# Query, key and value projections two pairs further ahead, and batch 2's pooling weights built in the attention stage

### Which function is being tuned?

```python
# 1. token pooling, 750 -> 375
h = gelu(gelu(x @ W1 + b1) @ W2 + b2)            # 128 -> 512 -> 512
imp = sigmoid(h @ W3 + b3) + 1e-5
cs = cumsum(imp / imp.sum() * 375)
Xnew = Wt(cs).T @ x                              # Wt: overlap of each token's interval with each cell
# 2. attention, 8 heads of 64, causal, distance bias
xn = layernorm(layernorm(Xnew)) * gamma + beta
q, k, v = (3-tap filter over tokens of w @ xn.T for each)
h = Xnew + softmax(q k.T * scale + bias, causal) v @ wout.T
# 3. feed-forward: shared network + 16 experts, each on the 375 tokens it scores highest
probs = softmax(layernorm(h) @ gate_w)
h = h + shared(layernorm(h)) + routed(top-k of probs)
```

### What was edited?

Four things change, and what is computed stays the same.

- Projections: body -1 projects pairs 0, 1 and 2 of batch 0 instead of pair 0 alone. Body b then projects pair 3 of batch b at step 0, and pairs 0, 1 and 2 of batch b + 1 at steps 2, 4 and 6; before, it was pairs 1, 2, 3 of batch b and pair 0 of batch b + 1. The value projections and transposes move likewise.
- The pooling weights of batch 2 (cell maxima on GpSimd, overlaps on VectorE, weights on ScalarE) are built in body -1 of stage two instead of in stage one.
- The normalised tokens of batch b + 2 are transposed and copied at step 4 of body b instead of step 7, and split by VectorE at step 5 instead of at step 0 of the next body.
- The waits that guard G1 and G2 follow the new order. The sigmoid of the last twelve batches moves from step 7 to step 6 of body -1, and the transpose of their cumulated sums from step 6 to step 7 of body 0.

```diff
--- before.py
+++ after.py
@@ -462,8 +462,6 @@
                     for k in range(TT_):
                         cell_max(pool, m, k)
                     normalise(pool, m)
-                for k in range(TT_):
-                    cell_max(pool, READY, k)
 
             @block.tensor
             def _(pe):
@@ -612,9 +610,6 @@
                     if 21 <= g < 24:
                         cell_weight(act, 1, 2 * (g - 21))
                         cell_weight(act, 1, 2 * (g - 21) + 1)
-                    if 27 <= g < 30:
-                        cell_weight(act, 2, 2 * (g - 27))
-                        cell_weight(act, 2, 2 * (g - 27) + 1)
                     if g in (23, 27):
                         take_n2T(act, (g - 23) // 4, bank[6])
                     gelu2(g, p, (0, 1))
@@ -733,13 +728,8 @@
                         cell_overlap(dve, 1, 2 * (g - 20) + 1)
                     if g in (23, 27):
                         split_n2T(dve, (g - 23) // 4)
-                    if g == 23:
-                        take_cs(dve, 2)
                     if g == 24:
                         take_pooled(dve, 1, bank[6])
-                    if 26 <= g < 29:
-                        cell_overlap(dve, 2, 2 * (g - 26))
-                        cell_overlap(dve, 2, 2 * (g - 26) + 1)
                 weigh(2 * B - 1, 3, B // 2 - 1)
                 copy_z(B // 2 - 1)
 
@@ -831,16 +821,11 @@
 
                 return READY <= m < B
 
-            def weights_ahead(m):
-
-                return READY < m < B
-
             block = two.enter_context(nc.Block())
 
-            def next_pair(b, h):
-
-                n = 4 * b + h // 2 + 1
-                return n // 4, n % 4
+            def projection_step(b, h):
+
+                return h + 2 if isinstance(b, int) and b == -1 else h
 
             def bodies(eng, body):
 
@@ -880,6 +865,11 @@
             def pair_before(b, c, back):
 
                 return b + (c - back) // 4, (c - back) % 4
+
+            def value_step(b, h):
+
+                p = projection_step(b, h)
+                return (b, 3) if p == 1 else (b + 1, (p - 3) // 2) if p < HEADS else (-1, 0)
 
             PARTS = ((2,), (1, 0))
             ORDER = ((2, 0), (2, 1)), ((1, 0), (0, 0), (1, 1), (0, 1))
@@ -943,9 +933,9 @@
                         else:
 
                             wait(pe, s_v, 4 * m + c - 1)
-                            if c == 2:
-                                wait(pe, s_pc, m - 1)
-                            if c == 1:
+                            if c == 0:
+                                wait(pe, s_pc, m - 2)
+                            if c == 3:
                                 wait(pe, s_lm, 2 * (m - 1))
                         for n_, (a, x_) in enumerate(PASSES):
                             last = nc.tensor.matmul(g[:, :XE], WQKT[:, a, n, c * 128:(c + 1) * 128], xnThl[:, u, x_],
@@ -969,8 +959,10 @@
                     last.then_inc(s_vtp, 1)
 
                 def pool_tokens(m):
-                    wait(pe, s_xh, 2 * m)
+                    wait(pe, s_xn, m)
                     wait(pe, s_tt, m - 3)
+                    if m == READY + 1:
+                        pe.wait_ge(s_csT, 2)
                     pool_with_weights(pe, m, G2)
 
                 def transpose_tokens(src, done):
@@ -984,14 +976,18 @@
                         c, part = h // 2, h % 2
                         if valid(b):
                             scores(b, c, part)
+                        if h == 0 and valid(b):
+                            project_qk(b, 3, u)
                         if (b, h) == (0, 0):
                             pe.wait_ge(s_pad, 4)
-                        m, d = next_pair(b, h)
-                        if part == 0 and valid(m):
-                            project_qk(m, d, m % 2)
+                        p = projection_step(b, h)
+                        if p in (2, 4, 6) and valid(b + 1):
+                            project_qk(b + 1, p // 2 - 1, v_)
+                        m, d = value_step(b, h)
                         if part == 1:
-                            if valid(b):
-                                transpose_v(b, c)
+                            n, e = (m, d - 1) if d else (m - 1, 3)
+                            if valid(n):
+                                transpose_v(n, e)
                             if valid(m):
                                 project_v(m, d, m % 2)
                         m, d = pair_before(b, c, 1)
@@ -1005,7 +1001,7 @@
                         if h == 1 and valid(b - 2):
                             m = b - 2
 
-                            pe.wait_ge(s_v, min(4 * b + 1, 4 * B))
+                            pe.wait_ge(s_v, min(4 * b + 3, 4 * B))
                             pe.wait_ge(s_lf, 3 * m + 3)
                             for t in range(NT):
                                 last = nc.tensor.transpose(G1[:E, t * PT_:(t + 1) * PT_], row[:, t, C:ROW],
@@ -1022,28 +1018,26 @@
                                                             OT[:, c_, t * PT_:(t + 1) * PT_], WOT[:, c_],
                                                             start=(c_ == 0), stop=(c_ == DC - 1))
                             last.then_inc(s_wo, 1)
-                        if (b, h) == (0, 6):
-                            pe.wait_ge(s_lnd, LN * READY + 1)
+                        if h == 4 and ahead(b + 2):
+                            wait(pe, s_g, LN * (b - 1) + 1)
+                            transpose_n2(pe, b + 2, G2)
+                        if (b, h) == (0, 7):
+                            pe.wait_ge(s_xh, 2 * (READY + 1))
                             transpose_cs(pe, B - HEAD, G2, s_zsum, s_cp)
                         if h == 6 and valid(b - 1):
                             m = b - 1
                             pe.wait_ge(s_gp, 4 * (m + 1))
-                            pe.wait_ge(s_g, LN * m + 1)
+                            pe.wait_ge(s_xh, cap(2 * (b + 3), 2 * B))
                             transpose_tokens(row, s_ttp)
                         if h == 7 and valid(b - 1):
                             m = b - 1
                             pe.wait_ge(s_tt, m + 1)
-                            pe.wait_ge(s_v, min(4 * b + 4, 4 * B))
+                            pe.wait_ge(s_v, min(4 * (b + 1) + 2, 4 * B))
                             wait(pe, s_pc, cap(m, B))
                             for t in range(NT):
                                 last = nc.tensor.matmul(G1[:PT_, t * E:(t + 1) * E], tT[:, t * PT_:(t + 1) * PT_],
                                                         gate[:], start=True, stop=True)
                             last.then_inc(s_lp, 1)
-                        if h == 7 and ahead(b + 2):
-                            if b == 0:
-                                pe.wait_ge(s_csT, 2)
-                            wait(pe, s_tt, b)
-                            transpose_n2(pe, b + 2, G2)
 
                 bodies(pe, body)
 
@@ -1078,16 +1072,19 @@
                 def body(b, u):
                     for h in range(HEADS):
                         c, part = h // 2, h % 2
-                        m, d = next_pair(b, h)
-                        if part == 0 and valid(m):
+                        p = projection_step(b, h)
+                        m, d = (b, 3) if p == 0 else (b + 1, p // 2 - 1)
+                        if p in (0, 2, 4, 6) and valid(m):
                             first_tap(m, d, 0)
                             first_tap(m, d, 1)
                         if part == 1:
-                            if valid(b):
-                                act.wait_ge(s_vtp, 4 * b + c + 1)
-
-                                wait(act, s_pv, 4 * (b - 2) + c + 1)
-                                nc.scalar.copy(V[:, b % 2, :, c * 128:(c + 1) * 128],
+                            m, d = value_step(b, h)
+                            n, e = (m, d - 1) if d else (m - 1, 3)
+                            if valid(n):
+                                act.wait_ge(s_vtp, 4 * n + e + 1)
+
+                                wait(act, s_pv, 4 * (n - 2) + e + 1)
+                                nc.scalar.copy(V[:, n % 2, :, e * 128:(e + 1) * 128],
                                                G1[:PT_, :NT * 128].rearrange("p (t d) -> p t d", d=128)
                                                ).then_inc(s_v, 1)
                             if valid(m):
@@ -1105,11 +1102,11 @@
                             copy_probs(m, d, 0)
 
                         m, k = (b + 3, h - 3) if h else (b + 2, TT_ - 1)
-                        if h not in (1, 2) and weights_ahead(m):
+                        if h not in (1, 2) and ahead(m):
                             cell_weight(act, m, k)
-                        if h == 7 and ahead(b + 2):
+                        if h == 4 and ahead(b + 2):
                             take_n2T(act, b + 2, G2)
-                        if (b, h) == (-1, 7):
+                        if (b, h) == (-1, 6):
```

(12 more changed lines are left out.)

### What did one profiled run look like?

One profiled execution on the slowest core, in us unless ns is written; L12 is line 12 of the kernel. 1 busy time (PEld: TensorE's weight loads), 2 busy tenths in 40 slices (PEclk: granted clock), 3 DMA queues, 4 the chain that ended last, 5 costly groups with the idle time before them and its releaser, 6 DMA issues. The chain is left out here.

```text
span 1347.6 us, 23186 instructions
## 1 busy us (share of the span) xinstructions
PE 1189.7 (88%) x7812; PEld 998.9 (74%) x7812; DVE 896.3 (67%) x2614; ACT 730.7 (54%) x1845; POOL 406.7 (30%) x379
## 2 busy tenths in 40 slices
PE   6999999999978999999999999999985998767663
PEld 6999999999966777777767777777763767555552
DVE  5656566656667988888898888897873888211210
ACT  2444534344457877778877777787871442222220
POOL 5000001302021444323244423231111001688885
PEclk9999999999989999999999999999996999987777
DMA  5100000000010000000000000000002000445452
GB/s 138 32 13 25 12 24 13 20 16 13 1 36 1 22 20 11 26 26 26 25 19 14 20 26 25 25 12 10 14 14 55 24 23 10 106 90 88 82 88 30
DMA packets 91800, 42.94 MB, mean 32 GB/s; under 512 B 31066, under 2 KB 88007, under 8 KB 91687
## 3 DMA queue, kind: packets, MB, share of 16 engines
q1 hardware_dynamic: 67207, 33.49, 9.2%
q0 software_dynamic: 23808, 6.69, 3.9%
q10 hardware_dynamic: 672, 1.31, 0.3%
HBM read 28.22 MB, written 9.65 MB: 28 GB/s over the span
## 5 line engine op out<-in xcount | busy, mean ns | idle before, releaser
L487 PE MATMUL bank<-h1hl,W2hl 128*128 128x376 f32 x1536 | 278.9, 337 | 2.6 <-DVE h1hl L643 2.6
L487 PEld LDWEIGHTS bank<-h1hl,W2hl 128*128 128x128 f32 x1536 | 265.2, 190 | 7.3 <-issue 4.3
L1057 ACT ACTIVATE P<-P,nmax 125x375 f32<-125x375 f32 (+2 forms) x384 | 189.8, 503 | 1.4 <-DVE nmax L1185 1.4
L587 ACT ACTIVATE h<-bank,b2c 128x375 f32<-128x375 f32 x128 | 73.8, 576 | 209.2 <-PE bank L487 209.2
L226 POOL TENSOR_SCALAR cellmax<-grid,csb 125x375 f32<-125x375 f32 x96 | 122.9, 1291 | 209.1 <-DVE csb L219 134.7
L1185 DVE CUSTOM_DVE_ANT_0 P<-bank,nbias 125x375 f32<-125x375 f32 (+2 forms) x384 | 138.9, 411 | 2.4 <-PE bank L898 2.2
L1067 ACT COPY PT<-bank 128x500 f32<-128x500 f32 (+1 forms) x256 | 127.5, 551 | 3.6 <-DVE OT L1199 2.6
L898 PE MATMUL bank<-QK 64*125 64x375 f32 (+2 forms) x768 | 117.7, 411 | 2.1 <-DVE nmax L1185 0.9
L911 PE MATMUL bank<-ident,P 125*128 125x125 f32 x768 | 111.3, 272 | 3.8 <-ACT P L1057 3.6
L1075 ACT ACTIVATE tap<-bank,qkd 128x375 f32<-128x375 f32 x128 | 68.8, 572 | 78.0 <-PE bank L951 77.8
L1651 ACT ACTIVATE hE<-bank,EB 128x375 f32<-128x375 f32 x64 | 36.8, 575 | 134.2 <-PE bank L1600 131.6
(11 more groups left out here) (209 smaller groups left out, 2302.0 us busy)
## 6 DMA issues: line engine op xcount, KB each, us to landing
X<-in_x_dram SPq DMA_DIRECT2D x31, 375.0 KB
EW<-in_L_ffn_w_dram SPq DMA_DIRECT2D x32, 256.0 KB
token_table<-row SPq DMA_DIRECT2D x16, 210.9 KB
tTall<-tT SPq DMA_DIRECT2D x16, 187.5 KB, 2.5
out_dram<-oS SPq DMA_DIRECT2D x16, 187.5 KB
tTall<-in_L_tok_W_dram ACTq DMA_DIRECT2D x1, 1024.0 KB, 8.9
EB<-in_L_ffn_b_dram SPq DMA_DIRECT2D x16, 62.5 KB
tok<-token_table,ids POOLq DMA_INDIRECT x48
```

Source lines behind the costliest of these rows:

```text
L487: last = nc.tensor.matmul(bank[4 + m % 2][:, :NE], W2hl[:, a, k, m * 128:(m + 1) * 128], h1hl[:, p, b, k], start=(k == 0 and n == 0), stop ...
L1057: nc.scalar.activation(P[:, 2 * r + q, SEG[i]:SEG[i] + w], P[:, 2 * r + q, SEG[i]:SEG[i] + w], ACT.Exp, bias=nmax[:, 2 * r + q, i:i + 1], ...
```

### How fast was the old version?

| what | value |
|---|---|
| median of 3 runs | 1348.55 us (1347.01 to 1349.37) |
| profiled execution: time, span | 1349.37 us, 1347.6 us |
| busy over the span | TensorE 88%, its weight loads 74%, VectorE 67%, ScalarE 54%, GpSimd 30% |
| TensorE busy, 300 to 365 us (stage one) | 65.00 of 65 us, granted clock 1.00 |
| TensorE busy, 365 to 385 us | 16.25 of 20 us, granted clock 0.84 |
| TensorE busy, 385 to 425 us (body 0) | 33.97 of 40 us, granted clock 0.91 |
| TensorE busy, 600 to 700 us (steady) | 94.53 of 100 us, granted clock 1.00 |
| VectorE, ScalarE busy, 600 to 700 us | 87.08, 78.77 of 100 us |
| TensorE busy, 1000 to 1040 us (drain) | 21.24 of 40 us, granted clock 0.76 |

### What was expected?

Stage two was taken as TensorE-bound in steady bodies, with its first body a chain of dependences. Head +18, steady bodies -10.5, last body -2, body 0 -1: +4.5 us, 1353 us, range 1343 to 1363.

### Faster or slower?

Run time went up by 0.78%.

The changed kernel takes 1358.7 us (median of 4, 1357.0 to 1360.63) against 1348.44 us before (median of 4, three of them those of the table ahead); the ratio is 1.0078, 95% interval 1.0058 to 1.0096. It is 10.3 us slower. The span of the profiled execution grows from 1347.6 to 1357.8 us.

What follows compares the result with a forecast made beforehand.

Steps and rivals of the forecast that it cites:

- The two extra pairs, about 16 us up to the first score maximum: Body -1 of stage two: each further pair adds about 6.4 us, plus 1.5 us for values' transpose and copy: 16 us.
- Batch 2's weights, about 2 us more: Body -1: six cell maxima, 1.23 us each on GpSimd, put the last overlap ahead of the first score maximum: +2 us.
- Body 0 wins 1 us, its projections being ready: Body 0 of stage two: with its projections ready, it wins about 1 us.
- The steady bodies win 0.8 us each, 10.5 us in all: Steady bodies: token copies leaving the body's end shorten waits for ScalarE's first tap, 0.8 us per body: -10.5 us over 13.
- Projecting further ahead wins nothing in the steady bodies: Steady bodies: the bank reuse behind the wait stays, so projecting further ahead wins nothing else there.
- The end wins 2 us: Last scored body: it loses two pairs' projections, most of which turns into waiting for the exponentials: -2 us.

### Why the direction was right and the size too small

The main cause of the measured 10.3 us (1348.44 to 1358.7 us, clear of the noise: ratio 1.0058 to 1.0096) is the chain at the start of stage two. Projecting and filtering two more pairs before the first scores, alone in the kernel before, cost 12.9 us of time, and put the first score maximum 16.07 us later. The steady bodies and the end gave back less than this. The forecast was 4.5 us: the loss at the start was larger and the gain in the steady bodies smaller than forecast, and the gain at the end larger. That the last miss made up part of the others is luck.

**The two extra pairs, about 16 us up to the first score maximum: right.** A pair was expected to take 6.4 us, and 1.5 us more for the values' transpose and copy. Measured were 8.45 us a pair, with TensorE idle 2.05 us for the value taps and 2.26 us for QK, the filtered queries and keys. One engine waits for another at each link: projection, ScalarE's tap, VectorE's two taps for Q and two for K, value projection, tap, two taps. The two pairs make 16.07 us alone. TensorE's half clock, below, is about 1.35 us of each 8.45.

**Batch 2's weights, about 2 us more: right in kind, a little small.** In the changed kernel the sixth cell maximum is ready at about 403.2 us, and the sixth overlap (403.28 us) stands before the first score maximum (403.81 us) in VectorE's queue. With these weights back in stage one the output projection of batch 0 came 2.8 us earlier after the first projection; of this 0.55 us stand in the first pair already (6.10 against 5.55 us), whose matmuls ran at a lower clock in the one trace. The medians differ by 5.6 us. Alone in the kernel before the same move cost 6.0 us by the medians and 4.9 us up to that output projection, since body -1 was too short there to hide 7.21 us of cell maxima.

**Body 0 wins 1 us, its projections being ready: wrong.** From the first score maximum to the output projection of batch 0 the changed kernel takes 59.35 us, before 58.69. With only the projections moved it is 60.94 us: +2.25 us, nothing won; the changed kernel shows less of it, as the tokens transposed early win 1.1 us here by themselves (57.58 us). What the prediction left out is TensorE's clock: of the 2.25 us, 2.24 stand between the values' transpose of step 1 and the end of the pooling matmuls, where the same instructions take 7.19 instead of 4.95 us. Stretches of the kernel before, and then of the changed one (stretch, its length, then busy us and instructions of TensorE, its weight loads, VectorE, ScalarE, GpSimd, then the granted clock, DMA share, GB/s):

```profile
379.00:389.00 10.00, 8.14 (x26) 5.25 (x25) 6.62 (x14) 6.36 (x8) 0.00 (x0) 0.50 0.26 79
393.00:409.00 16.00, 11.11 (x75) 8.32 (x75) 14.80 (x43) 10.27 (x30) 7.87 (x8) 1.00 0.08 25
```

```profile
385.00:393.00 8.00, 3.69 (x13) 2.75 (x12) 4.42 (x8) 2.61 (x5) 3.03 (x3) 0.50 0.19 55
393.00:401.00 8.00, 5.51 (x16) 3.49 (x16) 4.13 (x8) 3.01 (x6) 2.45 (x2) 0.50 0.00 0
379.00:413.00 34.00, 21.13 (x71) 16.42 (x70) 20.80 (x45) 17.14 (x36) 7.54 (x6) 0.50 0.08 24
```

From 379 us on both kernels are at a granted clock of 0.50, the lower level of 1.2 GHz. Before, that lasted until 389 us, and it was 1.00 from 393 to 409. In the changed kernel TensorE is idle between the links of the chain, and 0.50 stays until 413 us, into the dense pooling matmuls. So body 0 starts at half clock: these matmuls take 5.76 us instead of 4.09. Timelines, before and changed:

```profile
390.27 4.09 PE L252 MATMUL bank<-X,Wt 125*125 125x128 f32 x36
```

```profile
409.59 5.76 PE L252 MATMUL bank<-X,Wt 125*125 125x128 f32 x36
```

With 22 extra matmuls in the gaps of body -1 the clock stood at 1.00 from 385 to 393 us, a pair took 7.10 us, and batch 0's output projection came 3.0 us earlier after the first projection. The Trainium skill, in "TensorE: Matmul & The Clock Gate", section "What's actually happening", says that a hardware monitor switches the array between 1.2 and 2.4 GHz by how busy it has recently been; this pair of runs agrees, 0.50 without and 1.00 with the extra work in the same stretch. The clock adds to the chain and isn't its main part: with the extra matmuls the chain ran at full clock until about 393 us, body 0's first two steps at half clock again, and that kernel is still 8.6 us slower than before by the medians.

**The steady bodies win 0.8 us each, 10.5 us in all: the step that failed.** The mechanism was right: with the early transpose of the tokens as the only change, VectorE's 15.0 us of waits for the first tap and TensorE's 13.8 us for QK vanished, and the kernel took 1340.83 us, 8.7 us less. But the body went from 39.79 to 39.35 us, 0.44 us, in this run as in the changed kernel: 5.3 us in twelve bodies. The rest came back as smaller waits. TensorE's timeline in a body of the kernel before, from step 6 to step 1 of the next body:

```profile
612.49 0.27 PE L917 MATMUL bank<-ident,precw 125*128 125x125 f32 x1
612.86 0.90 PE L898 MATMUL bank<-QK 64*125 64x375 f32 x4
614.03 1.28 PE L951 MATMUL bank<-xnThl,WQKT 128*128 128x378 f32 x6 [0.27 <-DVE VT L1214]
615.28 0.86 PE L911 MATMUL bank<-ident,P 125*128 125x125 f32 x6
616.06 0.33 PE L917 MATMUL bank<-ident,precw 125*128 125x125 f32 x1
...
620.85 0.73 PE L1039 MATMUL bank<-gate,tT 128*125 128x16 f32 x6
621.43 0.52 PE L286 MATMUL bank<-ident,n 125*128 125x125 f32 x3
621.88 0.90 PE L898 MATMUL bank<-QK 64*125 64x375 f32 x4
622.70 1.32 PE L951 MATMUL bank<-xnThl,WQKT 128*128 128x378 f32 x6
623.86 0.80 PE L911 MATMUL bank<-ident,P 125*128 125x125 f32 x6
624.51 0.33 PE L917 MATMUL bank<-ident,precw 125*128 125x125 f32 x1
...
626.19 0.91 PE L898 MATMUL bank<-QK 64*125 64x250 f32 x8
628.18 0.56 PE L967 MATMUL bank<-ident,VT 128*125 128x128 f32 x3 [1.09 <-DVE QK L1237]
```

and of the changed kernel, from step 5 on, with two rows of VectorE (DVE):

```profile
628.03 0.54 PE L286 MATMUL bank<-ident,n 125*128 125x125 f32 x3
628.50 0.91 PE L888 MATMUL bank<-QK 64*125 64x250 f32 x8
...
631.04 0.27 PE L907 MATMUL bank<-ident,precw 125*128 125x125 f32 x1
631.24 0.90 PE L888 MATMUL bank<-QK 64*125 64x375 f32 x4
632.50 1.29 PE L941 MATMUL bank<-xnThl,WQKT 128*128 128x378 f32 x6 [0.36 <-DVE VT L1211]
632.78 0.55 DVE L302 TENSOR_TENSOR xnThl<-xnT,xnThl 128x375 fp32r<-128x375 f32 x1
633.82 0.86 PE L901 MATMUL bank<-ident,P 125*128 125x125 f32 x6
634.82 0.33 PE L907 MATMUL bank<-ident,precw 125*128 125x125 f32 x1
...
639.60 0.73 PE L1038 MATMUL bank<-gate,tT 128*125 128x16 f32 x6
640.26 0.90 PE L888 MATMUL bank<-QK 64*125 64x375 f32 x4
641.09 1.50 PE L941 MATMUL bank<-xnThl,WQKT 128*128 128x378 f32 x6
641.48 0.21 DVE L1284 TENSOR_TENSOR lg<-bank,lmax 125x48 f32<-125x48 f32 x1
642.42 0.80 PE L901 MATMUL bank<-ident,P 125*128 125x125 f32 x6
643.17 0.33 PE L907 MATMUL bank<-ident,precw 125*128 125x125 f32 x1
...
644.85 0.91 PE L888 MATMUL bank<-QK 64*125 64x250 f32 x8
645.82 0.56 PE L957 MATMUL bank<-ident,VT 128*125 128x128 f32 x3
```

Read the distances between starts. From scores to the values' transpose at step 1 it was 1.99 us (626.19 to 628.18) and is 0.97 us, which wins 1.02 us; ahead of step 6's scores another 0.17 us is won (0.37 to 0.20). Three groups of losses stand against these 1.19 us:

- Step 6, 0.38 us: the three distances from scores over projection and the transpose of P, the exponentials, to that of precw, their reciprocal sums, grow from 1.17, 1.25 and 0.78 us to 1.26, 1.32 and 1.00.
- The transposes of the new tokens, 0.10 us: they left the place behind the gate's matmuls, which shrinks from 1.03 us (620.85 to 621.88) to 0.66, and cost 0.47 us at step 5.
- Step 0, 0.27 us: from projection to P it grows from 1.16 to 1.33 us, from P to precw from 0.65 to 0.75.

That is 0.75 us lost and 0.44 us won, the 0.44 us of the body. The other distances of the body agree within 0.01 us.

By the timelines step 6 loses for two reasons. The copies that left step 7 now stand on ScalarE just before the values' copy and tap of step 5: VectorE's waits for the values' tap grow from 5.2 to 11.4 us in all, and TensorE waits 0.36 instead of 0.27 us for VT. And the split of the new tokens, 0.55 us, now stands in VectorE's queue ahead of step 6's score maxima and of precw. At step 0 TensorE comes 0.37 us sooner after the gate's matmuls than before, as the tokens' transposes are gone, but VectorE doesn't: the projection's second half goes to PSUM bank G1 and starts at 641.83 us, after VectorE has read the gate's logits out of it (641.48 to 641.69 us), and then TensorE waits for precw. The prediction named the ScalarE copies alone, and left 0.3 of 1.06 us per body for them; 0.6 us came back. No run takes the three apart.

**Projecting further ahead wins nothing in the steady bodies: right.** With the projections moved alone the body stays at 39.78 us and TensorE still waits 14.9 us for QK. The transpose of the values waits until PSUM bank G1 has been read by the taps of the pair projected one step before, however far ahead that pair is.

**The end wins 2 us: too small.** From batch 12's to batch 15's output projection the gain is 4.5 us, of which 3.6 us come with the projections moved alone and 1.15 us with the tokens transposed early alone. Without projections TensorE waits for the exponentials, as forecast, but only part of the freed time turns into it. Timeline of the changed kernel:

```profile
997.94 0.86 PE L901 MATMUL bank<-ident,P 125*128 125x125 f32 x6 [1.36 <-ACT P L1051]
```

The sum: +20.1 us instead of +17 up to batch 0's output projection, -5.3 instead of -10.5 in the steady bodies, -4.5 instead of -2 at the end: +10.3 us in stage two, where +4.5 was forecast. What stays open is how much batch 2's weights cost on their own in the changed kernel: 2.8 us by one pair of timelines within stage two, 5.6 us by medians. The time outside this stretch of stage two varies by up to 4 us between traces.

### What carries over to other kernels?

Work that is moved from a full pipeline into its filling is paid at the latency of its chain there (8.45 us for a pair here, 16.07 us for two). The draining end gave back 3.6 us for the two. A wait that is set by the reuse of a bank did not shrink here when its producer was moved further ahead (14.9 us with the projections moved alone, 13.8 before). When a burst of work is moved off one critical hand-over in a loop, look up what every engine that takes part in it hands over next after the new place, and count only the difference: of 1.19 us won per body 0.75 us came back in pieces of 0.07 to 0.22 us, most of which no list of waits had at its top.

### What did the hardware show?

With a chain that leaves TensorE idle 2 us at a time, its granted clock stayed at 0.50 for 34 us (379 to 413 us, where it was 10 us before), though TensorE was busy 3.69 to 5.51 of 8 us, and the next dense stretch paid too (36 matmuls 5.76 instead of 4.09 us).

22 matmuls in the idle time that nobody reads made that kernel's time ratio to before fall from 1.011 to 1.0062, of which the timeline shows 3.0 us.

The clock also differs between executions where the code doesn't. In stage one, from 183 to 189 us, it was 0.72 in the trace of the kernel before and 1.00 in that of the kernel with only the projections moved, whose stage one is the same; stage two began at 378.48 and 376.63 us.

```profile
183.00:189.00 6.00, 6.00 (x29) 5.98 (x30) 2.35 (x5) 0.57 (x1) 0.00 (x0) 0.72 0.00 0
183.00:189.00 6.00, 6.00 (x37) 5.98 (x37) 2.11 (x4) 1.71 (x4) 0.00 (x0) 1.00 0.00 0
```
